# Exponentials of 42 score banks as a polynomial on VectorE in a macaron block

**Profile.** One profiled execution on the slowest core, in us unless ns is written; L12 is line 12 of the kernel. 1 busy time (PEld: TensorE's weight loads), 2 busy tenths in 40 slices (PEclk: granted clock), 3 DMA queues, 4 the chain that ended last, 5 costly groups with the idle time before them and its releaser, 6 DMA issues.

```text
span 1138.5 us, 23902 instructions
## 1 busy us (share of the span) xinstructions
PE 1028.3 (90%) x7546; PEld 561.0 (49%) x7549; DVE 663.6 (58%) x1477; ACT 870.2 (76%) x1245; POOL 459.5 (40%) x671
## 2 busy tenths in 40 slices
PE   8998999989888688999899898989899999999995
PEld 4466999946555122222122222222223578999843
DVE  6898788767997422332134345356548686445655
ACT  4227777745887999999999999999998237777710
POOL 1003666557730424331221322431313345677755
PEclk8999999999999899999999999999999999999998
DMA  8911555445766221020201122020100955566655
GB/s 285 276 64 45 175 162 171 155 130 163 221 208 198 76 72 56 8 63 10 66 11 39 33 70 79 26 78 20 48 1 19 295 177 158 164 189 185 182 168 153
DMA packets 125717, 133.80 MB, mean 118 GB/s; under 512 B 13224, under 2 KB 111888, under 8 KB 125616
## 3 DMA queue, kind: packets, MB, share of 16 engines
q1 hardware_dynamic: 109056, 90.95, 25.1%
q0 software_dynamic: 14448, 39.47, 12.9%
q10 hardware_dynamic: 2112, 2.10, 0.5%
HBM read 80.43 MB, written 52.04 MB: 116 GB/s over the span
## 4 chain that ended last, share of the span: by engine, by line
PE 31%; ACT 24%; issue 14%; DVE 7%; POOL 2%; DVEq 1%; DMA 1%; ACTq 0%; POOLq 0%
ACT wide L2077 22%; PE banks L1961 6%; PE banks L2452 6%; PE banks L2377 5%; PE banks L2466 3%; PE banks L1935 2%; PE banks L2386 2%; PE banks L2440 1%; DVE x_res L1632 1%; POOL wide L2083 1%; PE banks L1453 1%; DVE wide L1681 1%; PE banks L1456 1%; PE banks L1975 1%; DVE attn_lines_parts L190 1%
## 5 line engine op out<-in xcount | busy, mean ns | idle before, releaser
L2077 ACT ACTIVATE wide<-banks 128x1536 f32<-128x1536 f32 (+1 forms) x384 | 491.7, 1484 | 5.4 <-PE banks L1935 3.8
L1961 PE MATMUL banks<-wide,attn_attend_v_now 128*32 128x512 f32 (+3 forms) x2560 | 287.8, 540 | 1.7 <-POOL wide L2083 1.6
L2083 POOL TENSOR_SCALAR_AFFINE_SELECT wide<-wide 128x256 f32<-128x256 f32 (+1 forms) x320 | 118.2, 398 | 384.2 <-ACT wide L2077 380.6
L1935 PE MATMUL banks<-attn_attend_q_now,attn_attend_k_now 32*128 32x512 f16 (+3 forms) x1280 | 150.6, 354 | 57.3 <-ACT wide L2077 54.2
L1935 PEld LDWEIGHTS banks<-attn_attend_q_now,attn_attend_k_now 32*128 32x128 f16 x1280 | 38.8, 91 | 291.8 <-ACT wide L2077 246.8
L668 POOL DMA_INDIRECT f_region<-xn_rows,f_token_of x79 | 78.6, 994 | 125.0 <-DVE f_token_of L899 82.7
L2128 DVE COPY sums<-banks 128x512 f32<-128x512 f32 x32 | 22.1, 691 | 163.3 <-PE banks L1961 163.3
L2452 PE MATMUL banks<-f_xnt 128*128 128x128 f32 x752 | 100.6, 277 | 4.0 <-DVE f_more L2678 3.2
L2452 PEld LDWEIGHTS banks<-f_xnt 128*128 128x128 f32 x752 | 91.3, 192 | 6.9 <-issue 6.1
L2565 POOL DMA_INDIRECT last_rows_in<-xn_rows,f_spare x72 | 68.8, 956 | 62.2 <-DVE f_stage L2626 24.3
L1961 PEld LDWEIGHTS banks<-wide,attn_attend_v_now 128*32 128x32 f32 x2560 | 56.5, 109 | 73.7 <-issue 71.8
(11 more groups left out here) (369 smaller groups left out, 1761.0 us busy)
## 6 DMA issues: line engine op xcount, KB each, us to landing
y_half<-f_xnt SPq DMA_DIRECT2D x94, 128.0 KB
y_slots<-wide SPq DMA_DIRECT2D x79, 128.0 KB, 1.7
attn_v<-f_more SPq DMA_DIRECT2D x32, 256.0 KB, 3.3
attn_attend_v_now<-attn_v SPq DMA_DIRECT2D x32, 256.0 KB, 3.3
x_res<-L_attn_x SPq DMA_DIRECT2D x8, 512.0 KB, 7.6
xn_rows<-f_w_all SPq DMA_DIRECT2D x8, 512.0 KB, 5.2
attn_q<-attn_lines_q_out SPq DMA_DIRECT2D x8, 512.0 KB, 3.6
attn_k<-attn_lines_k_out SPq DMA_DIRECT2D x8, 512.0 KB, 4.3
```

The source lines that it names most:

```text
L1935: last = pe.matmul(score[i % SLOTS][:, j, column:column + columns(u)], k_now[rows, kt * P:(kt + 1) * P], q_now[rows, qc * QW + c0:(qc + 1) ...
L1961: last = pe.matmul(out_bank[qc][rows, c0:QW], v_now[:, kt, rows], probs[:, place, column:column + columns(u)], start=(kt == 0), stop=(u == ...
L2077: act.activation(probs_flat[:, at:at + width_of[i]], score_flat[i % SLOTS][:, 0:width_of[i]], ACT.Exp, scale=SCALE).then_inc(sem.exp_done, 1)
L2083: pool.affine_select(out=part, in_=part, compare_op=ALU.is_ge, fill=0.0, base=0, pattern=[[0, part.shape[1]], [1, P]], channel_multiplier= ...
```

**Starting point.**

| what | value |
|---|---|
| time, median of 3 | 1143.38 us (1141.79 to 1145.16) |
| the profiled execution's own time | 1140.52 us |
| its span | 1138.5 us |
| TensorE busy | 1028.3 us (90%) |
| ScalarE busy | 870.2 us (76%) |
| VectorE busy | 663.6 us (58%) |
| GpSimd busy | 459.5 us (40%) |
| L2077, exponentials, 384 strips | 491.7 us busy |
| L1961, values, 2560 matmuls | 287.8 us busy |
| L1935, scores, 1280 matmuls | 150.6 us busy |

**Computes.**

```python
L_q = exterior(q1, q2)            # 6 values, divided by their norm
L_k = exterior(k1, k2)
JL_k = L_k @ _J6.T
attn = jnp.einsum('bqhc,bkhc->bhqk', L_q, JL_k) * scale    # scale = 6 ** -0.5
attn = jnp.where(causal, attn, -jnp.inf)
attn = jax.nn.softmax(attn, axis=-1)
v = (x @ W_v + b_v).reshape(B, T, H, d_head)
out = jnp.einsum('bhqk,bkhd->bqhd', attn, v).reshape(B, T, D)
return out @ W_o + b_o
```

**Patch.** In 42 strips the third bank is left out of the scores and of ScalarE's exponential. TensorE writes that bank's scores into the resting bank a few strips ahead (RAISED lists, for each group, the step at which this is done and the strip it belongs to). VectorE evaluates exp(SCALE * s) as a polynomial of s by a copy, four scalar_tensor_tensor and one tensor_scalar, and writes it to the strip's place in SBUF. The first three of these six operations read the resting bank, the last three read SBUF only; TensorE may write the bank again after the third. VectorE's additions of projections are put in order of their steps among the polynomials.

```diff
+RAISED_ONE, RAISED_TWO, RAISED_THREE = ((9, 12), (12, 15)), ((17, 19), (20, 24), (27, 30)), ((33, 37), (36, 39), (40, 44), (43, 46))
+RAISED_LATE = ((35, 38), (39, 44))
+RAISED = ((*RAISED_ONE, RAISED_TWO[-1], *RAISED_THREE), (*RAISED_ONE, *RAISED_TWO, *RAISED_LATE),
+          (*RAISED_ONE, *RAISED_TWO, *RAISED_THREE), (*RAISED_ONE, *RAISED_TWO, *RAISED_LATE),
+          (*RAISED_ONE, *RAISED_TWO), (), RAISED_TWO[1:], (*RAISED_ONE, *RAISED_TWO))
+CURVE_SHIFTS, CURVE_LEAD = (16.014255523681640, 156.95928955078125, 2205.241943359375, 249265.078125), 1.022718549847923e-07
+CURVE_STEPS, CURVE_SCORES_READ = 5, 3
...
     def tensor(pe):
+        def wait_raised():
+            if asked[0]:
+                pe.wait_ge(sem.raise_step, CURVE_STEPS * (asked[0] - 1) + CURVE_SCORES_READ)
+        def scores_to_raise(g, i):
+            strip = raised_at[g][i]
...
+            pe.wait_ge(sem.sums_kept, QC * g + sum(i > pv_step[last_of[qc]] for qc in range(QC - 1)))
+            if projected[0]:
+                pe.wait_ge(sem.proj_added, projected[0])
...
+            wait_raised()
+            pe.matmul(rest_bank(i), k_now[rows, kt * P:(kt + 1) * P], q_now[rows, qc * QW:(qc + 1) * QW], start=True, stop=True
+                      ).then_inc(sem.raise_scored, 1)
...
         def scores(g, i):
...
+                if j == WIDE - 1 and (g, i) in raised_order:
+                    continue
...
         def weigh(g, side, two, u, uses):
...
+            if kt == 0:
+                wait_raised()
             pe.wait_ge(sem.exp_done, N * g + last_strip[u] + 1)
+            if raised_before(g, u):
+                pe.wait_ge(sem.raised, raised_before(g, u))
...
         def project(two, qc, half, copied, uses):
...
+            wait_raised()
...
         def step(g, side, two, i):
...
+            if i in raised_at[g]:
+                scores_to_raise(g, i)
...
     def scalar(act):
...
+                width = (WIDE - 1) * QW if (g, i) in raised_order else width_of[i]
+                act.activation(probs_flat[:, at:at + width], score_flat[i % SLOTS][:, 0:width], ACT.Exp, scale=SCALE
                                ).then_inc(sem.exp_done, 1)
...
+        def raise_scores(g, i):
+            strip = raised_at[g][i]
+            n = raised_order[g, strip]
+            into, score_of = probs[:, strip % RING * WIDE + WIDE - 1, :], rest_bank(i)
+            dve.wait_ge(sem.pv_done, U * g + held_by[strip - RING] + 1)
+            dve.wait_ge(sem.raise_scored, n + 1)
+            done = CURVE_STEPS * n
+            dve.tensor_copy(into, score_of).then_inc(sem.raise_step, 1)
+            dve.wait_ge(sem.raise_step, done + 1)
+            dve.scalar_tensor_tensor(curve[:], into, CURVE_SHIFTS[0], score_of, ALU.add, ALU.mult).then_inc(sem.raise_step, 1)
+            dve.wait_ge(sem.raise_step, done + 2)
+            dve.scalar_tensor_tensor(into, curve[:], CURVE_SHIFTS[1], score_of, ALU.add, ALU.mult).then_inc(sem.raise_step, 1)
+            dve.wait_ge(sem.raise_step, done + 3)
+            dve.scalar_tensor_tensor(into, into, CURVE_SHIFTS[2], curve[:], ALU.add, ALU.mult).then_inc(sem.raise_step, 1)
+            dve.wait_ge(sem.raise_step, done + 4)
+            dve.scalar_tensor_tensor(into, into, CURVE_SHIFTS[3], curve[:], ALU.add, ALU.mult).then_inc(sem.raise_step, 1)
+            dve.wait_ge(sem.raise_step, done + 5)
+            dve.tensor_scalar(into, into, CURVE_LEAD, 1.0, ALU.mult, ALU.add).then_inc(sem.raised, 1)
+        def between(g, first, end, halves, two):
+            for i in range(first, end):
+                if i in halves:
+                    qc, half = halves[i]
+                    add_half(two, qc, half)
+                    if half:
+                        add_up(two, qc)
+                if i in raised_at[g]:
+                    raise_scores(g, i)
...
         def group(g, side, two):
...
-                if side == 0 and qc == 1 and later(g):
-                    add(two - 1, QC - 1)
+                if qc < QC - 1:
+                    first, end = ((0, 16), (16, 31), (31, N))[qc]
+                    halves = {i: done for i, done in projections(g, side).items() if first <= i < end and (later(g) or side == 1)}
+                    between(g, first, end, halves, two - 1 if side == 0 else two)
...
-                if side == 1 and qc in (1, 2):
-                    for done in ((0,) if qc == 1 else (1, 2)):
-                        add(two, done)
...
```

More of the change, by code:

```diff
@@ L1762, in attend @@
     shares = sb("shares", [P, QW // HR])
+    curve = sb("curve", [P, QW])
     sums, below, heads = core.sums, core.below, core.heads
@@ L1767, in attend @@
     sem = semaphores(nc, tag, "w_loaded mask_turn stat_turn load_turn scores_ready exp_done masked pv_done sums_kept chain_step holds_ready divided heads_ready "
-                "proj_done proj_added rest_kept stats_done")
+                "proj_done proj_added rest_kept stats_done raise_scored raise_step raised")
     q_loaded, kv_loaded = ring_semaphores(nc, f"{tag}_q_loaded", QC), ring_semaphores(nc, f"{tag}_kv_loaded", QC)
@@ L1821, in attend, with raised_before @@
     assert pv_step[last_of[1]] < 18 and pv_step[last_of[2] + 1] > 25
+    raised_at = [dict(pairs) for pairs in RAISED]
+    raised_order = {(g, strip): n for n, (g, strip) in enumerate((g, strip) for g in range(ALL) for strip in raised_at[g].values())}
+    for strips in raised_at:
+        for i, strip in strips.items():
+            (u, _, _), = score_banks[WIDE * strip + WIDE - 1]
+            assert u not in diagonal and first_column(u) == 0 and pv_step[held_by[strip - RING]] <= i < strip
+    def raised_before(g, u):
+        return max([raised_order[g, strip_of[u, h]] + 1 for h in range(HG) if (g, strip_of[u, h]) in raised_order
+                    and place_of[u, h][0] % WIDE == WIDE - 1] + [0])
     def rested(g, i):
@@ L1923, in tensor @@
     def tensor(pe):
+        asked, projected = [0], [0]
+        def wait_raised():
[3 more added lines that the diff above has]
+            strip = raised_at[g][i]
+            (u, h, _), = score_banks[WIDE * strip + WIDE - 1]
+            qc, kt, _ = units[u]
+            rows = slice(h * HR, (h + 1) * HR)
+            pe.wait_ge(q_loaded[qc], 16 * (g + 1))
+            pe.wait_ge(kv_loaded[qc], 32 * (g + 1))
+            pe.wait_ge(sem.sums_kept, QC * g + sum(i > pv_step[last_of[qc]] for qc in range(QC - 1)))
+            if projected[0]:
+                pe.wait_ge(sem.proj_added, projected[0])
+            if rested(g, i):
+                pe.wait_ge(sem.rest_kept, rested(g, i))
+            if g == 0 and i > max(at for _, at in late_at):
+                pe.wait_ge(lines_sem.k_ready, 2 * BLOCKS)
+            wait_raised()
+            pe.matmul(rest_bank(i), k_now[rows, kt * P:(kt + 1) * P], q_now[rows, qc * QW:(qc + 1) * QW], start=True, stop=True
+                      ).then_inc(sem.raise_scored, 1)
+            asked[0] += 1
         def scores(g, i):
@@ L1972, in project @@
                 pe.wait_ge(sem.proj_added, before)
+            wait_raised()
+            projected[0] = before + 1
             for j in range(2):
@@ L2076, in group @@
                 at = i % RING * WIDE * QW
-                act.activation(probs_flat[:, at:at + width_of[i]], score_flat[i % SLOTS][:, 0:width_of[i]], ACT.Exp, scale=SCALE
+                width = (WIDE - 1) * QW if (g, i) in raised_order else width_of[i]
+                act.activation(probs_flat[:, at:at + width], score_flat[i % SLOTS][:, 0:width], ACT.Exp, scale=SCALE
                                ).then_inc(sem.exp_done, 1)
@@ L2249, in group @@
                     routing.statistics(dve, 0, HT)
-                if side == 1 and qc in (1, 2):
-                    for done in ((0,) if qc == 1 else (1, 2)):
-                        add(two, done)
-                        if g == GATE + 3:
-                            dve.wait_ge(sem.stats_done, 3 * QC - 3 + done)
-                            routing.statistics(dve, HT + done * BT, BT)
+                if g == GATE + 3 and qc == 1:
+                    dve.wait_ge(sem.stats_done, 3 * QC - 3)
+                    routing.statistics(dve, HT, BT)
         dve.tensor_reduce(holds[:, 0:1], core.ident[:].rearrange("p (j r) -> p j r", r=HR)[:, :, 0:DH], mybir.AxisListType.XY, ALU.add)
```

**Estimate beforehand.** ScalarE was taken to set the pace in attention, busy 491.81 of 497.20 us. About 16 us saved there, less 5 us of waits in seven groups, left 11 us: 1132 us, range 1127 to 1140.

**Outcome.** Change in run time: +2.5%.

The changed kernel takes 1171.95 us (median of 8 runs, 1170.18 to 1174.07) against 1143.47 us (8 runs, 1141.79 to 1145.16): ratio 1.0251, 95% interval 1.0239 to 1.0263. It is 28.5 us slower. Nearly all of it lies in attention: from the first to the last exponential 526.8 us pass where 497.3 us passed before, 29.5 us of the 31.1 us by which the two profiled spans differ (1169.6 and 1138.5 us).

The account below looks back on a forecast made before the run.

Parts of the forecast that it names:

- The saving of 16 us on ScalarE: Attention exponentials: 512 columns fewer save 0.38 us in each of 42 strips, about 16 us off ScalarE.
- 4.4 us of VectorE per bank, and its idle time enough to hold them: VectorE in attention: six operations cost at most 4.4 us per bank, 185 us in all, within its idle 299 us.
- 0.2 us of TensorE for each matmul that runs alone: Score matmuls moved to another bank: about 0.2 us each on TensorE, 8 us in all, under its idle 54 us.
- 0.5 to 1 us lost in each of the seven groups, 5 us in all: Groups that raise banks: late polynomials behind division chains make TensorE wait, also at step 22's projection; 5 us lost in all.
- a step of scores and values leaves TensorE 0.02 us: TensorE in attention: a step fills 1.32 of 1.34 us, so its lead over ScalarE is two strips at most.
- The strongest way to the other side: VectorE late at most of 42 banks, TensorE waiting 0.5 us or more beyond the saving: 1149 us; chance of slower 0.06.

**Why the prediction was wrong.**

The forecast was 1132 us, and the kernel took 1171.95 us: 28.5 us slower than before instead of 11 us faster.

**The main cause** is that VectorE's polynomials, about 4.1 us each behind its other work in one in-order program, end too late for TensorE. With five of their six steps cut to 64 of 512 columns and nothing else touched (the short polynomials, below), the kernel took 1138.5 us, 33.5 us less. The latest banks are those whose scores TensorE writes at steps 17 and 20, behind the division of a finished chunk: without these 11 of 42 the kernel took 1146.55 us, and without the five of step 17 alone 1153.54 us. In the fourth group the scores of step 17 are ready at 595.07 us, VectorE takes them up at 596.77 us and ends them at 600.90 us; TensorE stands still for 0.82 us at the request of step 20 and for 1.41 us at the values, and ScalarE then for 2.39 us.

**The saving of 16 us on ScalarE**, 42 strips shorter by 512 columns at 0.38 us each, was sound as a rate and a little low. Its own terms, 1.34 us for a strip of 1536 columns and 1.16 us for one of 1280, give 0.36 us and 15 us. Back to back in the changed kernel, a strip of 1536 columns starts the next 1.33 us later and one of 1024 columns 0.90 us later: 0.43 us, or 18 us for 42. It was not collected: ScalarE's busy time fell by only 8.5 us (491.7 to 483.2), and its idle time rose by 38.1 us (5.4 to 43.5). The difference, 29.6 us, is what the stage grew by. The busy time fell by less than the saving because 104 strips start after a wait and not 23, and such a strip does not overlap the one before it: a strip of 1536 columns then counts with its own 1.45 us and not with 1.33 us. At 0.12 us for each of the 81 that is an estimate of 9.7 us. Even with polynomials of 1.95 us only 4.7 us were gained.

**4.4 us of VectorE per bank, and its idle time enough to hold them**, was right in size (mostly 4.05 us) and of no use. Over the stage VectorE went from 198.0 to 364.2 us busy out of 526.9. A bank has to be done within a few strips of its request, and there VectorE was full: 4.83 of the 5.0 us from 596.4 to 601.4. **0.2 us of TensorE for each matmul that runs alone**, 8 us, was about right too: with the short polynomials TensorE is busy 6.7 us more than before (442.9 to 449.6).

**The step that failed is "0.5 to 1 us lost in each of the seven groups, 5 us in all".** Measured against a saving of 18 us, about 47 us were lost. Taken by group, with 0.43 us of saving for each bank, the seven groups lost 4.2, 12.4, 5.6, 7.5, 6.5, 1.4 and 7.9 us, and the group without a bank, the sixth, 2.0 us. The place was named correctly: a polynomial that ends late behind the division chain, then a wait for the resting bank (the PSUM bank that holds the early scores and, in turn, projections). Nor was it wrong that a step of scores and values leaves TensorE 0.02 us; that 1.32 us is the distance of two such steps of TensorE that wait for nothing (533.93, 535.25 and 536.57 us in the kernel before), and the lines given for it do not show it. Three terms were missing.

1. *The delays chain.* In the fourth group the bank of step 12 keeps VectorE until 592.96 us, so the division itself starts late and the bank of step 17 waits 1.70 us for VectorE; where no bank is asked for before step 17 it waits 1.01 us. The 31 banks without steps 17 and 20 lose 3.4 us net, these 11 alone 10.4 us, both together 28.5 us.
2. *TensorE's granted clock.* It stands at 1.2 GHz for 38.9 us of the stage instead of 8.2 us. Of the 30.7 us that are new, 23.9 us start in a wait for the banks of steps 17 and 20 or at most 0.9 us behind one, in groups 2, 4, 5 and 8. The other 6.8 us start 6.2 us into groups 2 and 6, where TensorE had waited up to 1.02 us for exponentials and before any bank of the group is asked for; for these no link to the polynomials is shown. The run with short polynomials, which has the same matmuls, has 8.6 us. The price of such a stretch shows in the sixth group, which has no polynomial at all. Below it is in the kernel before, then in the changed kernel, then in the kernel without the request at step 17 (stretch, its us, busy time and count of TensorE, weight loads, VectorE, ScalarE, GpSimd, then the granted clock):

```profile
683.50:748.40 64.90, 60.87 (x544) 18.44 (x548) 28.98 (x53) 62.05 (x48) 24.10 (x45) 1.00 0.16 50
```

```profile
704.30:771.20 66.90, 62.40 (x546) 18.68 (x548) 29.00 (x53) 62.69 (x48) 24.46 (x45) 0.97 0.16 49
```

```profile
693.70:760.30 66.60, 62.46 (x544) 18.66 (x548) 29.00 (x53) 62.59 (x49) 24.54 (x45) 0.97 0.16 49
```

   In the six runs without such a stretch there this group takes 64.9 to 65.4 us, in the two with 3.4 us at 1.2 GHz 66.6 and 66.9 us: 1.2 to 2.0 us more. The changed kernel has 30.7 us more of that, nine times as much: by this group an estimate of 11 to 18 us. Executions of one kernel among themselves give less. From its mean clock and span, the kernel with short polynomials has 29.5 us at 1.2 GHz in one execution, which took 1137.5 us, and 47.9 us in another, which took 1141.9 us; the changed kernel 51 and 70 us, at 1170.2 and 1172.0 to 1172.8 us. That is 0.1 to 0.24 us for each us at 1.2 GHz, wherever in the span it lies, or 3 to 7 us for 30.7. So the clock is worth 3 to 18 of the 47 us. The larger part is then the waits themselves: the third group had both late banks and no fall of the clock, and lost 5.6 us. No clock term was in the forecast.
3. *GpSimd.* Three of the six steps read SBUF alone. Beside the two with two SBUF operands a mask of 256 columns takes mostly 0.7 to 0.9 us instead of 0.41 us, and the values of step 14 start 0.91 us late; beside GpSimd's additions of 2.4 us each one such step took 2.73 us, and ScalarE waited 1.6 and 1.8 us ahead of strip 18 in the first two groups. The forecast did not look at GpSimd. The Trainium skill, "SBUF — State Buffer", section "SBUF: two separate sides", says that a VectorE instruction with two SBUF inputs and a GpSimd instruction that reads SBUF shut each other out for a whole instruction, whichever starts first; both directions appear in this case's traces. This is not the main cause: with three of the polynomial's six steps cut it made no difference whether those on SBUF or those on PSUM were cut (1148.35 and 1147.77 us).

**The strongest way to the other side** was the right one, VectorE's chain late and TensorE waiting, but it was put at 1149 us with a chance of 0.06, as a fixed loss per bank. It did not allow for delays that feed each other. A fixed loss per bank fails in itself: 11 of the 42 banks carry 25.4 of the 28.5 us.

What stays open is how the 47 us divide between direct waits and the clock beyond these bounds, and why the clock fell at some waits and not at others.

**What to carry to other kernels.**

Work moved to an idle engine is not priced by that engine's idle time but by its latency at the place: the request, what the engine has ahead of it in program order, the work itself, and the step that needs it, set against each other as times. Where the engine that has to wait had only 0.02 us to spare in a step of 1.34 us, as TensorE here, it cannot catch up after a late hand-over, and it may pay again if its clock drops. Before moving elementwise work to VectorE, look at which of its steps read SBUF twice and what GpSimd does at that time.

**What the runs showed of the hardware.**

- TensorE's granted clock fell from 2.4 to 1.2 GHz after waits that were short: before the fall at 601.4 us the engine had stood still for 0.82 and 1.41 us with work between. In the third group it stood still for 1.41 and 0.65 us at the same steps (before 537.4 and 539.4 us) and the clock stayed at 2.4 GHz. With a stretch of 3.4 us at 1.2 GHz the sixth group took 1.2 to 2.0 us more, although ScalarE and not TensorE is the busiest engine there.
- Masks of 128x256 on GpSimd take 0.41 us beside VectorE's steps that read PSUM (L2237, L2239, L2241) and up to 0.9 us beside L2243 and L2245, which read two SBUF operands. A mask of 128x128 takes 0.29 us beside the steps that read PSUM, 0.47 us beside L2247, a tensor_scalar with one SBUF operand, and 0.74 us beside L2245 and L2247 together.
